# A row sum kept in DRAM by adding transfers, and instructions moved at the borders of two attention steps

**Trace summary.** How to read it: one execution, slowest core, us unless ns; L and a number is a source line. 1 busy time by engine, 2 the same in 40 slices (tenths; PEclk the granted TensorE clock), 3 DMA queues, 4 the chain that set the end, 5 groups by cost and what they waited for, 6 DMA issues and landing times. The chain is left out here.

```text
span 3532.9 us, 39449 instructions
## 1 busy us (share of the span) xinstructions
PE 3190.9 (90%) x14712; PEld 1346.1 (38%) x14712; DVE 2656.6 (75%) x3718; ACT 2092.8 (59%) x2205; POOL 537.2 (15%) x274
## 2 busy tenths in 40 slices
PE   7799999797799999786999999889999998899988
PEld 3222222263344444442444444444444443322223
DVE  4699999676999999858999999762422334388884
ACT  2577777445899999627998998232111112377762
POOL 1167666330000000000000000110000000011100
PEclk9899999897899999997999999999999999999999
DMA  6100000212112111122111111220111104100101
GB/s 161 38 30 30 36 24 36 70 44 72 18 31 41 31 30 33 27 75 92 37 44 39 36 36 36 84 81 24 42 45 45 45 33 104 40 25 24 65 25 48
DMA packets 120325, 165.82 MB, mean 47 GB/s; under 512 B 38696, under 2 KB 72360, under 8 KB 115048
## 3 DMA queue, kind: packets, MB, share of 16 engines
q1 hardware_dynamic: 82560, 138.91, 11.4%
q0 software_dynamic: 37632, 25.17, 4.9%
HBM read 158.36 MB, written 30.87 MB: 54 GB/s over the span
## 5 line engine op out<-in xcount | busy, mean ns | idle before, releaser
L204 PE MATMUL banks<-arena 128*128 128x512 f32 (+4 forms) x2736 | 950.0, 500 | 55.9 <-ACT arena L1761 12.0
L653 PE MATMUL banks<-arena 128*32 128x512 f32 x7168 | 812.3, 600 | 65.0 <-DVE arena L532 45.1
L1577 DVE SCALAR_TENSOR_TENSOR arena<-arena 128x2048 bf16<-128x2048 f32 x272 | 642.4, 2362 | 1.1
L204 PEld LDWEIGHTS banks<-arena 128*128 128x128 f32 (+3 forms) x2736 | 431.2, 174 | 525.6 <-issue 466.2
L1722 ACT ACTIVATE arena<-arena 128x2048 uint8<-128x2048 f32 x240 | 480.1, 2001 | 149.2 <-DVE arena L1595 91.0
L1727 ACT ACTIVATE arena<-arena 128x2048 int8<-128x2048 f32 x240 | 478.4, 1993 | 0.0
L1414 PE MATMUL banks<-arena 128*128 128x512 f32 x1024 | 447.0, 594 | 17.2 <-ACT arena L1742 17.2
L653 PEld LDWEIGHTS banks<-arena 128*32 128x32 f32 x7168 | 207.1, 110 | 635.5 <-issue 386.8
L397 ACT ACTIVATE banks<-arena 128x1024 f32<-128x1024 f32 x330 | 369.1, 1119 | 124.1 <-DVE arena L532 120.5
L1365 PE MATMUL banks<-arena 128*128 128x512 bf16 (+1 forms) x1280 | 424.4, 479 | 0.0
L532 DVE SCALAR_TENSOR_TENSOR arena<-banks,arena 128x1024 f32<-128x1024 f32 x330 | 388.2, 1218 | 13.0 <-PE banks L653 0.9
(11 more groups left out here) (172 smaller groups left out, 2647.1 us busy)
## 6 DMA issues: line engine op xcount, KB each, us to landing
arena<-adjT POOLq DMA_DIRECT2D x48, 512.0 KB, 14.3
arena<-c SPq DMA_DIRECT2D x24, 1024.0 KB, 4.5
arena<-adjT SPq DMA_DIRECT2D x16, 1024.0 KB, 6.3
arena<-adj SPq DMA_DIRECT2D x16, 1024.0 KB, 5.1
arena<-x SPq DMA_DIRECT2D x12, 1024.0 KB, 9.9
x<-arena SPq DMA_DIRECT2D x32, 256.0 KB, 2.0
y<-arena SPq DMA_DIRECT2D x32, 256.0 KB, 3.4
arena<-L_U SPq DMA_DIRECT2D x4, 1024.0 KB, 7.7
```

The costliest lines, as they stand in the source:

```text
L204: last = nc.tensor.matmul(out, lhsT, rhs, start=(n == 0), stop=(n == len(pairs) - 1))
L653: last = nc.tensor.matmul(sums(par, b)[i * Q:(i + 1) * Q, :], Vs[:, par, jt, b * Q:(b + 1) * Q], tile_[:, i * BANK:(i + 1) * BANK], start= ...
L1577: return own.put(nc.vector.scalar_tensor_tensor(masked[:, :], Es[u][:, :], tables[u][:, PLUS, h:h + 1], Es[u][:, :], ALU.is_gt, ALU.mult, ...
```

**Old kernel.**

| | us |
|---|---|
| median of three runs | 3536.72 |
| profiled execution, its own time | 3535.09 |
| span of its trace | 3532.9 |
| TensorE busy | 3190.9 (90%) |
| VectorE busy | 2656.6 (75%) |
| ScalarE busy | 2092.8 (59%) |
| GpSimd busy | 537.2 (15%) |
| products of row 0 of step one begin | about 867 |
| last product of A of step two begins | 2296.43 |
| mean of a ScalarE copy of 128x512 from a bank (the L1944 group) | 0.595 |
| VectorE's wait for the last sum, at the end of step two | 6.5 |

**Computes.**

```python
h = jnp.maximum(_layernorm(x), 0.0)
x = x + L1(h, adj, ...)          # below
h = jnp.maximum(_layernorm(x), 0.0)
x = x + L2(h, adj, ...)          # q, k, v = h @ W + b; masked softmax of q k^T; @ v; relu

def L1(X, S, W1, W2, W3, U1_0, U1_1, U2_0, U2_1, gamma, beta):
    def _adj_from_feats(Xa):                     # nucleus: keep the top 0.9 of the softmax's mass
        logits = (Xa @ W1) @ W2 @ (Xa @ W3).T
        order = jnp.argsort(-logits, axis=1)
        vals = jnp.take_along_axis(logits, order, axis=1)
        csum = jnp.cumsum(jax.nn.softmax(vals, axis=1), axis=1)
        k_i = jnp.sum(csum < 0.9, axis=1) + 1
        ...                                      # entries after the first k_i are masked out
        return jax.nn.softmax(masked, axis=1)
    S = S + jnp.eye(n)
    R = S / S.sum(axis=1, keepdims=True)
    Z = 0; Xf, Xa = X, X
    for s in range(2):
        A = _adj_from_feats(Xa)
        Xf, Xa = R @ Xf, A @ Xa
        Z = Z + (Xf @ U1s[s] + Xa @ U2s[s])
    Y = X + Z
    return layernorm(Y) * gamma + beta
```

**Change tried.** The running sum lives in DRAM. At the start SyncE copies X there; for each row ScalarE copies Z from its bank into one of two tiles (`move_z`), and GpSimd starts a transfer that adds the tile to the row in DRAM (`add_z`). `sum_y`, its stores and its loads are gone. TensorE makes folds 2, 3 and the biases after the first product of R instead of ahead of it. Between the steps `post_sum` of row 13 stands ahead of the turning of row 14, the keys of rows 13 and 14 stand later, and ScalarE moves the turned groups ahead of the keys. In the first round of step two ScalarE moves the last half of row 15 one pass earlier. At the end of step two the tiles of `DotFront` are four deep instead of two, the norms run four rows ahead of the moves, the copy of the last sums stands between them, and `hidden` writes to the place of XF, for which it waits on the last product of R. Renamed semaphores and arguments are left out of the diff.

```diff
         sp.dma_start(dst, self.x_dram[span, :, :].rearrange("t p d -> p t d")).then_inc(self.x_in[c], 16)
 
     def load_y(self, sp, c):
+        for added in self.m.y_added:
+            sp.wait_ge(added, 16 * (T + (c + 1) * self.TC) // 2)
         span = slice(c * self.TC, (c + 1) * self.TC)
         sp.dma_start(self.Y[:, span, :], self.y_dram[span, :, :].rearrange("t p d -> p t d")).then_inc(self.y_in[c], 16)
 
-    def gpsimd(self, pool):
-        pool.wait_ge(self.g_in, 32)
-        for t in range(T):
-            pool.wait_ge(self.x_in[t // self.TC], 16)
+    def bias_on_gpsimd(self, pool, c):
+        if c == 0:
+            pool.wait_ge(self.g_in, 32)
+        pool.wait_ge(self.x_in[c], 16)
+        for t in range(c * self.TC, (c + 1) * self.TC):
             self.nc.gpsimd.tensor_tensor(self.x1(t), self.x1(t), self.beta[:, :], ALU.add).then_inc(self.biased, 1)
 
     def vector(self, dve):
@@ -1064,17 +1067,19 @@
 
         def normalise(t):
             act.wait_ge(self.nmr_ready, t + 1)
-            if t >= 2:
-                act.wait_ge(self.out_ready, t - 1)
-            nc.scalar.activation(self.n1[:, t % 2], self.Y[:, t], ACT.Identity, bias=col(m.nmr, t), scale=col(m.rstd, t)) \
+            if t >= 4:
+                act.wait_ge(self.out_ready, t - 3)
+            nc.scalar.activation(self.n1[:, t % 4], self.Y[:, t], ACT.Identity, bias=col(m.nmr, t), scale=col(m.rstd, t)) \
                 .then_inc(self.n1_ready, 1)
 
         def hidden(t):
             act.wait_ge(self.nmr2_ready, t + 1)
-            if t >= 2:
-                act.wait_ge(self.turned, t - 1)
-                act.wait_ge(self.c_ready, t - 1)
-            nc.scalar.activation(self.hs[:, t % 2], self.Y[:, t], ACT.Relu, bias=col(self.nmr2, t), scale=col(self.rstd2, t)) \
+            if t == 0:
+                act.wait_ge(r_done, 2 * T)
+            if t >= 4:
+                act.wait_ge(self.turned, t - 3)
+                act.wait_ge(self.c_ready, t - 3)
+            nc.scalar.activation(self.hs[:, t % 4], self.Y[:, t], ACT.Relu, bias=col(self.nmr2, t), scale=col(self.rstd2, t)) \
                 .then_inc(self.h_ready, 1)
 
         def norms(t):
...
@@ -1259,27 +1264,18 @@
                 sp.dma_start(adjs[1][:, :, :], adjT[:, :, g % T * P:(g % T + 1) * P].rearrange("t p n -> p t n")) \
                     .then_inc(adj_in[1], 16)
 
-            def store_y(g):
-                sp.wait_ge(y_ready, g + 1)
-                sp.dma_start(y_drams[g // T][g % T, :, :], ys[:, :]).then_inc(y_stored, 16)
-
-            def load_y(g):
-                sp.wait_ge(y_stored, g * 16)
-                sp.dma_start(ys[:, :], y_drams[0][g % T, :, :]).then_inc(y_loaded, 16)
-
             for dst, src in ((Wq, qk[0]), (Wk, qk[1]), (bq[:, :], qk_biases[0]), (bk[:, :], qk_biases[1])):
                 sp.dma_start(dst, src).then_inc(fold_in, 16)
             for k in range(KD + 1):
                 sp.wait_ge(fold_moved, k + 1)
                 sp.dma_start(fold_dram[k, :, :], xas[:, k % 2]).then_inc(fold_stored[k % 2], 16)
             load_u(0)
+            sp.dma_start(y_dram.rearrange("t p d -> p t d"), XA[:, :, :]).then_inc(y_begun, 16)
             for i in range(T):
                 if i >= 2:
                     store_xa(i - 2)
                 if i < END:
                     store_xf(i)
-                if i >= BEHIND:
-                    store_y(i - BEHIND)
             store_xa(END - 1)
             store_xa(END)
             load_adj(T)
@@ -1287,52 +1283,55 @@
             for u in range(2):
                 sp.wait_ge(xf_stored[u], 16 * T // 2)
             sp.dma_start(XF[:, :, :], xf_dram.rearrange("t p d -> p t d")).then_inc(f_in, 16)
-            store_y(END - 1)
             sp.wait_ge(m_done, T)
-            for c in range(QUARTERS - 1):
+            sp.wait_ge(y_begun, 16)
+            for c in range(QUARTERS):
                 load_xa(c)
-            store_y(END)
-            load_xa(QUARTERS - 1)
             sp.wait_ge(z_done, T)
             load_u(1)
-            load_y(T)
-            for g in range(T, 2 * T + BEHIND):
-                if g + 1 < 2 * T:
-                    load_adj(g + 1)
-                if g == 2 * T - 1:
-                    sp.wait_ge(acc_ready, 2 * len(acc_at))
-                    sp.wait_ge(taken, 2 * T)
-                    front.load_y(sp, 0)
-                    front.load_rows(sp)
-                    front.load_x(sp, 0)
-                if g >= T + BEHIND:
-                    store_y(g - BEHIND)
-                    if g - BEHIND + 1 < 2 * T:
-                        load_y(g - BEHIND + 1)
-                if g == 2 * T - 1:
-                    front.load_y(sp, 1)
-                    front.load_y(sp, 2)
-                if g == 2 * T:
-                    sp.wait_ge(r_done, 2 * T)
-                    sp.dma_start(Wv[:, :, :], wv_dram).then_inc(next_in, 16)
-                    sp.dma_start(M[:, :, :], fold_dram[0:KD, :, :].rearrange("k p d -> p k d")).then_inc(next_in, 16)
-                    sp.wait_ge(m_done, 2 * T)
-                    for c in range(1, QUARTERS):
-                        front.load_x(sp, c)
-            sp.wait_ge(y_stored, 16 * 2 * T)
+            for g in range(T + 1, 2 * T):
+                load_adj(g)
+            sp.wait_ge(acc_ready, 2 * len(acc_at))
+            sp.wait_ge(taken, 2 * T)
+            front.load_y(sp, 0)
+            front.load_rows(sp)
+            front.load_x(sp, 0)
+            front.load_y(sp, 1)
+            front.load_y(sp, 2)
+            sp.wait_ge(r_done, 2 * T)
+            sp.dma_start(Wv[:, :, :], wv_dram).then_inc(next_in, 16)
+            sp.dma_start(M[:, :, :], fold_dram[0:KD, :, :].rearrange("k p d -> p k d")).then_inc(next_in, 16)
+            sp.wait_ge(m_done, 2 * T)
+            for c in range(1, QUARTERS):
+                front.load_x(sp, c)
             front.load_y(sp, QUARTERS - 1)
 
         @block.gpsimd
         def _(pool):
+            def add_z(g):
+                pool.wait_ge(z_moved, g + 1)
+                if g >= T:
+                    pool.wait_ge(y_added[g % 2], g // 2 * 16)
+                pool.dma_start(y_dram[g % T, :, :], ys[g % 2][:, :], accum_op=ALU.add).then_inc(y_added[g % 2], 16)
+
             for g in range(2 * T):
                 adj = adjs[g // T]
+                if g == BEHIND + 1:
+                    pool.wait_ge(y_begun, 16)
+                if g > BEHIND:
+                    add_z(g - BEHIND - 1)
                 if g < T:
                     if g:
                         pool.wait_ge(r_done, g)
                     pool.dma_start(adj[:, :, :], adjT[:, :, g * P:(g + 1) * P].rearrange("t p n -> p t n")).then_inc(adj_in[0], 16)
                 pool.wait_ge(adj_in[g // T], g % T * 16 + 16)
                 nc.gpsimd.tensor_tensor(adj[:, g % T], adj[:, g % T], m.ident[:, :], ALU.add).then_inc(adj_ready, 1)
-            front.gpsimd(pool)
+            add_z(2 * T - 3)
+            front.bias_on_gpsimd(pool, 0)
+            add_z(2 * T - 2)
+            add_z(2 * T - 1)
+            for c in range(1, QUARTERS):
+                front.bias_on_gpsimd(pool, c)
 
         @block.tensor
         def _(pe):
...
@@ -1430,6 +1429,7 @@
 
             def post_keys(g):
                 pe.wait_ge(ht_ready, Begun.halves)
+                pe.wait_ge(t_moved, Begun.groups)
                 for s_, w in enumerate(keys):
                     last = accumulate(nc, core.bank(5)[64:128, s_ * P:(s_ + 1) * P], [(w[:, k], xaT(g)[:, k]) for k in range(KD)])
                 last.then_inc(kq_done, 1)
@@ -1457,10 +1457,6 @@
                 i, j = g % T, g - BEHIND
                 if i + 3 < T:
                     logits(g + 3)
-                if g == 0:
-                    fold(2)
-                    fold(3)
-                    fold_biases()
                 r_product(g, 0, 6)
                 if i >= BEHIND:
                     post_turn(j, 0)
@@ -1476,6 +1472,10 @@
                 if i >= 1:
                     turn(g - 1, (2, 3))
                 r_product(g, 14, T)
+                if g == 0:
+                    fold(2)
+                    fold(3)
+                    fold_biases()
                 if i >= 1:
                     a_product(g - 1)
 
@@ -1488,20 +1488,21 @@
             post_turn(END - 2, 0)
             post_turn(END - 2, 1)
             r_product(END, 0, 2)
-            post_keys(END - 2)
+            post_sum(END - 2)
             turn(END - 1, (0, 1))
             r_product(END, 2, 4)
             turn(END - 1, (2, 3))
-            post_sum(END - 2)
+            r_product(END, 4, 5)
+            post_keys(END - 2)
             a_product(END - 1)
             post_turn(END - 1, 0)
             post_turn(END - 1, 1)
+            r_product(END, 5, 7)
+            turn(END, (0, 1))
+            r_product(END, 7, 8)
+            turn(END, (2, 3))
+            r_product(END, 8, 9)
             post_keys(END - 1)
-            r_product(END, 4, 5)
-            turn(END, (0, 1))
```

(155 more changed lines are left out.)

**Estimate beforehand.** VectorE was taken as the gate inside both steps, with TensorE nearly as full. Gains in the rows, between the steps, at the folds and at the end made about 32 us, less some 3: 29 us, so 3508 us, range 3490 to 3527.

**Effect.** New time over old: 0.9919, so faster.

The changed kernel takes 3507.88 us (median of four runs, 3501.53 to 3511.64) against 3535.86 us for the kernel before on the same chip; the ratio is 0.9919 with a 95% interval of 0.9901 to 0.9936. The profiled execution took 3508.54 us, its span is 3506.8 us, which is 26.1 us less than the 3532.9 us before.

What follows compares the result with a forecast made beforehand.

Steps and rivals of the forecast that it cites:

- the place of the weight folds in the first round: Folds moved behind the first product of R: ScalarE's passes are held up less, a gain of 2 us.
- the end of step two: Norms four rows ahead remove most of the 5.60 us wait and smaller ones behind it, a gain of 4 us.
- The rows of the two steps: Sum off VectorE: step one 13 rows of about 0.7 us, 9 us; step two 0.5 us a row, 6 us.
- The first reason: Between the steps, the 7.03 us sum leaves the stretch from row 14's turning to its product: about 4 us earlier.
- The second came about: Step two's first round: the 11.10 us wait mostly goes, with VectorE's waits for the sums; 7 us counted.
- New waits of ScalarE: Deduction of some 3 us from the summed gains for new waits of ScalarE.
- The strongest way to a slower kernel: ScalarE's copies delay the product by 0.6 us, 32 adding transfers slow adjacency loads: 3548 us; chance of slower 0.05.

**Why the prediction came close, and where it was wrong.**

The forecast was 3508 us, the kernel takes 3507.88 us, down from 3535.86. That the total fits this closely is luck: two terms were wrong by 15 and by 16 us in opposite directions. In the profiled executions the span fell by 26.1 us.

The largest single cause of the shorter time is the place of the weight folds in the first round, and it was put at 2 us. TensorE now makes folds 2, 3 and the biases behind the first product of R, and ScalarE collects the last of them a round later. That is 17.0 us in the trace, and putting the folds and their copies back, and nothing else, raised the time to 3521.59 us. The step that failed was to count only that ScalarE's passes are held up less. ScalarE waited 8.54 us for the last fold and 7.70 us for the product behind it, and ScalarE's pass is what VectorE waits for next: 7.80 and 9.03 us. The term rested on no row of that round; the waits of the two other engines stood in the trace of the kernel before.

The second step that failed is the end of step two. It was forecast as a gain of 4 us from norms four rows ahead; it is a loss of 11.9 us. The forecast took the one wait of 5.60 us ahead of a turning and did not ask what GpSimd does at that time. Its twelve additions of beta now come right behind its last adding transfer, and one VectorE instruction on 128x1 was held for 13.15 us beside them. Without these additions the kernel took 3486.26 us and the hold was gone; with two rows ahead in place of four it took 3501.18 us and the hold stayed, at 13.15 us. That VectorE is free of the sum there is no use, since the copy that TensorE waits for stands behind the held instruction.

The rows of the two steps were forecast at 9 and 6 us and gave 7.3 and 7.2 us, so the sizes held. The reason held in part. VectorE was the gate: a filler of 0.68 us in the sum's place put the pitch of a row back to 41.91 and 41.94 us, where it had been 41.93 and 41.95. But the forecast took the add as won in full in step one, 0.7 us a row. It gave 0.28 us there and 0.41 us in step two (0.5 us had been forecast); then the next limit was reached, with ScalarE as one of those waited for in step one. Which engine limits step two now was not tested; TensorE is busy 49.48 of 50 us there. The rest came from a place the forecast had put elsewhere: VectorE's single waits of 5.35 and 3.51 us for the sum near the end of each step, which it had looked for in the first round of step two. That part is read from the trace; no run put these waits back.

Between the steps 4 and 7 us were forecast and 5.5 and 7.1 us measured. The first reason is confirmed: with only the order of sum, keys and turning put back (on TensorE, and ScalarE's copies with it) the stretch of rows 13 to 15 took 6.0 us more, though the whole kernel only 1.0 us more, which is within the noise. The second came about in another way than said: VectorE had not waited for the sums in that round but 5.37 us for logits that TensorE had queued behind the last sum. With ScalarE's move of the last half one pass later, as before, TensorE waited 10.63 us again, VectorE 4.62 us, and the stretch took 5.55 us more (the whole kernel 1.4 us more, again within the noise).

New waits of ScalarE for 3 us were taken off the sum. No stretch shows them by themselves, and the 6.1 us lost behind the last stretch stood in no term. The strongest way to a slower kernel, copies that delay the product of A by 0.6 us a row and transfers that slow the adjacency, came true in a small part. TensorE's waits for ScalarE ahead of that product rose from 7.8 to 11.7 us in eight rows of step one, 0.5 us a row, but its waits for ScalarE ahead of the turnings fell from 7.6 to 1.6 us, and the rows became shorter. In step two the waits ahead of the product stayed as they were (5.0 and 4.8 us over ten rows). The adding transfers took 4.1 us from issue to landing and no compute engine waited for them.

What stays open: why the twelve additions held VectorE's instruction for all of their 12.85 us here, while before no instruction took more than 1.50 us beside them. Of the 6.1 us lost in the profiled span behind the last stretch, 3.8 us lie at one stop of TensorE of 3.13 us in the fourth layer. It waited there for nothing that the profile shows, and the stop is missing in five of the six kernels that were tried from the changed one, so it is not the change's. Why it comes, and the other 2.3 us, stay open.

**What to carry to other kernels.**

When an engine is off the gate, look at who waits for the one that waits for it: the order of folds, product and copies cost VectorE 17 us through ScalarE, in one round. Taking work off the gating engine pays only down to the next limit, here 0.28 to 0.41 of some 0.5 us a row, and a filler of the same length in the same place measures where that is. When GpSimd's elementwise work is moved, look at which VectorE instruction it now runs beside, however small that instruction is.

**What the runs showed of the hardware.**

A VectorE instruction of 128x1 with two inputs in SBUF, 0.16 us by itself, took 13.15 to 13.16 us in all six profiled kernels where GpSimd ran its twelve additions of 128x512 beside it (the changed kernel and five experiments), and 0.16 us in the one where the additions were left out. In one other alignment, in the kernel before, the same additions stretched instructions with two SBUF inputs to at most 1.50 us. The forecast took GpSimd as nearly idle and had no term for its additions.

The adding transfers of 256 KB from SBUF to DRAM cost GpSimd 0.88 us each and landed after 4.1 us, against 3.4 us for SyncE's plain stores of the sum, of the same size, before (medians). The Trainium skill, in "DMA: Bandwidth & Descriptors", section "Anatomy of one DMA — SWDGE (gpsimd) path", gives a fit of 2.0 us plus the bytes over 436e3 for transfers that GpSimd starts, from which an estimate for 256 KB is 2.6 us. The measured 4.1 us lies above it, and the measurement decides for transfers that add.
